# Two chained attention layers on eight cores: a start with constant matmuls, an earlier projection, another order of roundings, and a constant written by DMA

## The chip, the cores and the metric

The kernel runs as one program on the 8 cores of one Trainium2 chip. Cores 0 to 3 are on one die, 4 to 7 on the other. The time is the device time in microseconds (us) of the slowest core. The cores don't speak to each other, so each runs its own course, and the last to end sets the time.

TensorE is written PE here, VectorE DVE, ScalarE ACT, GpSimd POOL, and SyncE, which issues the DMAs, SP.

## The reference

Two layers of full self-attention follow each other over 4 images of 256 channels and 64 x 64 positions (n = 4096), all in float32. Cut to what matters:

```python
# layer 0
q = conv1x1(x, Wq0, bq0); k = conv1x1(x, Wk0, bk0); v = conv1x1(x, Wv0, bv0)   # 64 channels each
energy = einsum('bcn,bcm->bnm', q, k)                       # 4096 x 4096
att = softmax(energy.reshape(b, hw * hw))                   # over the whole matrix
x = gamma0 * conv1x1(einsum('bcm,bmn->bcn', v, att), Wo, bo) + x
# layer 1
q, k = Wq1 x + bq1, Wk1 x + bk1     # 32 channels;   v = Wv1 x + bv1   # 256 channels
attention = softmax(einsum('bdi,bdj->bij', q, k), axis=-1)
x = gamma1 * einsum('bcj,bij->bci', v, attention) + x
```

## The kernel before

Two cores share an image. Each holds the whole image, 8 chunks (NC) of 512 positions, as `xs` (128 partitions, chunk, 2 channel halves, 512). Products keep more digits than TensorE's fast format by a split in two: a value is rounded (`xhi`, `phi`, `w0_hi`, made by ACT mostly) and the remainder is formed by a subtraction (`xlo`, `plo`, `w0_lo`, made by DVE or POOL), and each product is the sum of three: hi times hi, lo times hi, hi times lo. A projection of one chunk is therefore six matmuls of 128x512 (3 products, 2 channel halves), recorded in the trace as L506: four that read `xhi` and two that read `xlo`. In the trace `xhi` and `xlo` are called `phi` and `plo`, since they share memory.

**The start, layer 0's projections.** SP issues the loads: `xs` chunk 0, the weights `w0raw` (part of `att` in the trace), the per-channel constants `pc`, `xs` chunk 1, the identity matrix `ident`, then the other six chunks. DVE rounds the weights (L1120) and forms their remainder (L1122). ACT rounds chunk n with `input0(n)` (L841), and rounds q and k out of PSUM (L855, L858) once the chunk's six q/k matmuls are done. DVE forms the remainders of q and k in `low0(n)` (L1127, three operations). Every engine follows one list, `ORDER0`, made by `order_of_projections`. QK_HI, QK_LO and VALUES are projections on PE; ENERGY i is a block of q times k products (L556, four matmuls of 512 columns fill two banks), and DVE moves it out of PSUM (L1153). Energy block 0 needs `low0(0)`. On DVE the remainders of chunks 0 and 1 stand ahead of `low0(0)`, a fixed order in the code. The three parts of a loop turn that the change and the prediction touch are these (before):

```python
for n in range(XBUF - 2):         # ScalarE, ahead of the list: chunks 0 and 1
    input0(n)
...
if n + 2 < XBUF:                  # ScalarE, behind the q and k roundings of chunk n
    input0(n + 2)
```

**The middle, layer 0's attention.** A ring of 21 places holds exponentiated blocks. There are 128 blocks (BLOCKS); block i is rounded into `phi` (L894 on ACT, L1209 on DVE, L1067 on POOL), its remainder into `plo` (L1225 on DVE, L1081 on POOL), and PE multiplies it by the values in `attend0(i)` (L575, four matmuls). From block 109 on the rounding goes round ACT, POOL, DVE in turn (`hi_on`), and DVE forms every remainder. In this last part PE also projects finished chunks out with float32 matmuls (`project_out`, L595), and SP loads the image again into `xs` as its ring places come free (L463).

**The constant.** Layer 1's energies take two extra rows of ones, `ks[K1:K1R]` (partitions 96 and 97, 4096 columns). POOL writes them with a memset (L1075) at block ONES_AT = 111, between its roundings of blocks 110 and 113, once all energies of layer 0 have been computed, since `ks` is read by them.

**Layer 1** projects, computes row maxima, exponentiates and multiplies by values in 4 chunks of queries (QC), and adds the result to `xs`.

Of the kernel before, what the change touches and what calls it, by code (L numbers as in the profile page):

```python
# [30 lines left out]
P = 128  # L31
# [23 lines left out]
          + [(IN_VALUES, s) for s in range(2, VALUES_PLACES)] + [(IN_WEIGHTS, 0)])  # L55
RING = len(PLACES)
AHEAD = RING - 2
E_AHEAD = AHEAD + 2
EBUF = 3
EBANK = 2  # L60
# [11 lines left out]
MOVE_AT = 4  # L72
SHARES_AT = BLOCKS - AHEAD + 6
FOLD_AT = 2 * P
ONES_AT = BLOCKS - AHEAD + 2
WO_AT = {BLOCKS - 18: 0, BLOCKS - 13: 3, BLOCKS - 12: 4, BLOCKS - 8: 5, BLOCKS - 6: 6, BLOCKS - 4: 1, BLOCKS - 2: 2}
WO_ORDER = list(WO_AT.values()) + [NC - 1]
WO_BANK = {0: 2, 3: 4, 4: 6, 5: 4, 6: 6, 1: 4, 2: 6, NC - 1: 2}
# [43 lines left out]
def order_of_projections():  # L122

    steps = []
    for n in range(NC + 1):
        if n < NC:
            steps += [(QK_HI, n), (QK_LO, n)]
        if n >= 1:
            steps += [(VALUES, n - 1), (ENERGY, 2 * n - 2)]
        if n < NC:  # L130
            steps.append((LOW, n))
        if n >= 1:
            steps.append((ENERGY, 2 * n - 1))
        if n >= 2:
            steps.append((TURN, n - 2))
    return steps
# [68 lines left out]
def build(nc, x, weights, wo0, percol, ident_d, out):  # L205
    ctx = ExitStack()
    with ctx:
        def sb(name, shape, dt):
            return ctx.enter_context(nc.sbuf_tensor(name, shape, dt))
# [17 lines left out]
        def zacc(n):  # L227

            return att[:, n * 3 * WIDE:(n * 3 + 1) * WIDE]
# [27 lines left out]
        bqk1 = sb("bqk1", [P, 1], F32)  # L257
        bv1 = sb("bv1", [P, CT], F32)
        bv1g = sb("bv1g", [P, CT], F32)
        ones = sb("ones", [P, 1], F32)  # L260

        rmax = sb("rmax", [P, BLOCKS], F32)
        lane_max = sb("lane_max", [P, NC], F32)
# [185 lines left out]
        @block.sync  # L449
        def _(sp):  # L450
            sp.dma_start(xs[:, 0, :, :], x[:, 0, :, :]).then_inc(x_loaded[0], 16)
            sp.dma_start(w0raw, weights[:, 0:W0]).then_inc(w0_loaded, 16)
            sp.dma_start(pc[:], percol).then_inc(pc_loaded, 16)
            for n in range(1, NC):
                sp.dma_start(xs[:, n, :, :], x[:, n, :, :]).then_inc(x_loaded[n], 16)
                if n == 1:
                    sp.dma_start(ident[:], ident_d).then_inc(ident_loaded, 16)
            sp.dma_start(w1raw, weights[:, W0:W0 + W1]).then_inc(w1_loaded, 16)
            sp.dma_start(wo0s[:], wo0).then_inc(wo_loaded, 16)

            for n in range(NC):
                sp.wait_ge(*lo_done(last_block((IN_X, n))))
                sp.dma_start(xs[:, n, :, :], x[:, n, :, :]).then_inc(x_again[n], 16)  # L463

            def z_over(n):

                sp.wait_ge(z_scale, z_count(n))
                sp.dma_start(z_dram[n], rzg[:, n, :]).then_inc(z_out, 16)
                sp.wait_ge(z_out, 16 * (n + 1))
                if n >= 2:  # L470

                    sp.wait_ge(y_ready, (n - 1) * CT)
                sp.dma_start(zrow[:, n % 2, :],
                             z_dram[n].rearrange("q t -> (q t)").partition_broadcast(P)).then_inc(z_in, 16)

            def store(n):
                for k in range(CT):

                    sp.wait_ge(y_ready, n * CT + k + 1)
                    sp.dma_start(out[:, n, k, :], xs[:, n, k, :]).then_inc(out_stored, 16)  # L480

            z_over(0)
            z_over(1)
            store(0)
            z_over(2)
            store(1)
            z_over(3)
            store(2)
            store(3)

            sp.wait_ge(out_stored, 16 * QC * CT)

        @block.tensor
        def _(pe):
            mm = nc.tensor.matmul


            pe.wait_ge(w0_rounded, 1)

# [258 lines left out]
            def sum_over_keys(n, bank):  # L758
                pe.wait_ge(sum_halves, n + 1)
                for q in range(TPC):  # L760
                    last = mm(ps[:, bank, q:q + 1], zacc(n)[:, q * P:(q + 1) * P], ones[:], start=True, stop=True)
                last.then_inc(sum_keys, 1)

            products = ((phi, 0), (phi, 1), (plo, 0))
# [61 lines left out]

            pe.wait_ge(rows_in, 1)
            pe.wait_ge(unit_free, UNITS)
            pe.wait_ge(ones_set, 1)
            energies1(0, 0)  # L830
            for n in range(QC):
                chunk1(n, n == QC - 1)
# [2 lines left out]
        def _(act):  # L835
# [8 lines left out]
                act.wait_ge(p0_turned, n + 1)  # L844
                nc.scalar.copy(v_low[:, cols(n)], ps[:, turn_bank(n), :]).then_inc(p0_vout, 1)

            for n in range(XBUF - 2):
                input0(n)

            act.wait_ge(pc_loaded, 16)  # L850
            for piece, n in ORDER0:
                if piece == QK_LO:
# [8 lines left out]
                    if n == 0:  # L861
                        act.wait_ge(ident_loaded, 16)
                        nc.scalar.copy(ident_r[:], ident[:]).then_inc(ident_rounded, 1)
                    if n + 2 < XBUF:
                        input0(n + 2)
                elif piece == VALUES:

                    act.wait_ge(p0_v, n + 1)
# [4 lines left out]
                        last = nc.scalar.activation(dst[:, n % 2, :], ps[:, 1, :], ACT.Identity,  # L873
                                                    bias=pc[:, BV0:BV0 + 1])
                    last.then_inc(p0_vhi, 1)
                    if n + XBUF < NC:
                        input0(n + XBUF)
                elif piece == TURN:
                    copy_turned(n)
# [141 lines left out]
        def _(pool):  # L1021
# [38 lines left out]
            for i in range(BLOCKS):  # L1060
                if hi_on(i) == ON_POOL:
                    pool.wait_ge(s0_exp, i + 1)
                    if i >= SLOTS:
# [2 lines left out]
                    settled(pool)  # L1066
                    nc.gpsimd.tensor_scalar(phi[:, i % SLOTS, :], ring(i), 1.0, 0.0,  # L1067
                                            ALU.mult, ALU.add).then_inc(hi_pool, 1)
                if i == ONES_AT:

                    pool.wait_ge(s0_energy, BLOCKS)
                    pool.wait_ge(*hi_done(max(j for j in range(i) if hi_on(j) == ON_POOL)))
                    pool.wait_ge(*lo_done(max(j for j in range(i) if lo_on_pool(j))))
                    settled(pool)
                    nc.gpsimd.memset(ks[K1:K1R, :].bitcast(F32), 1.0).then_inc(ones_set, 1)  # L1075
                    pool.wait_ge(ones_set, 1)
                if lo_on_pool(i):

                    pool.wait_ge(*lo_done(i - 1))
# [399 lines left out]
```

## Time and profile before

| | us |
|---|---|
| median of 3 runs | 621.66 (621.44 to 621.87) |
| profiled execution, its own time | 622.41 |
| its span on the slowest core (core 0) | 620.6 |
| spans of all cores | 618.5 to 620.6 |
| PE busy in the span | 582.1 |
| DVE busy in the span | 500.0 |
| ACT busy in the span | 487.2 |
| POOL busy in the span | 270.4 |

The span is counted from the first to the last instruction of a core; 1.8 us of the profiled time lie around it. Busy shares are averages over stages that have different limits, so each stage is read on its own: who waits for whom, and until when. Times in rows are us from the core's first instruction. The granted clock (PEclk) is a share of 2.4 GHz: 1.00 is the upper of TensorE's two levels, 0.50 the lower, 1.2 GHz. At the very start the column reads 1.00 although matmuls of 512 columns start 0.43 us apart, which is the lower level; at the upper one they start 0.23 us apart.

### The profile page before, as it was taken

How to read it: one execution, taken by the hardware profiler on the slowest of the kernel's cores; microseconds unless marked ns; L12 is line 12 of the kernel's file. 1: busy time of each engine (PE TensorE's matmuls, PEld its weight loads, DVE VectorE, ACT ScalarE, POOL GpSimd, SP SyncE). 2: the span in 40 equal slices, each digit the busy share in tenths (PEclk: the TensorE clock that was granted, in tenths of full speed). 3: DMA queues.
4: the chain of work that ended last, by engine and by line, in shares of the span. 5: the costliest groups of instructions: out<-in, count | busy, mean ns of one | idle time of the engine just before them, and what ended most of it. 6: DMA issues, size and time to landing. Idle time of an engine off the chain costs nothing.

```text
span 620.6 us, 7119 instructions; the slowest of 8 cores (618.5 to 620.6 us)
## 1 busy us (share of the span) xinstructions
PE 582.1 (94%) x2510; PEld 455.0 (73%) x2510; DVE 500.0 (81%) x629; ACT 487.2 (78%) x663; POOL 270.4 (44%) x124
## 2 busy tenths in 40 slices
PE   4998999999999999997998989899999999998996
PEld 3776777777777777765666878687788878886885
DVE  3798999999999999999889886867666778775334
ACT  4886999999999999998966545355788878885652
POOL 0862466656565666665225615655566610000000
PEclk9999999999999999997998999899999999999999
DMA  8200000000000000008100000000010001202000
GB/s 247 78 2 1 0 1 0 3 0 1 0 2 0 1 0 2 1 20 213 39 1 1 1 1 0 1 1 1 0 18 1 1 0 35 51 18 51 2 0 35
DMA packets 5364, 12.86 MB, mean 21 GB/s; under 512 B 1232, under 2 KB 1488, under 8 KB 5328
## 3 DMA queue, kind: packets, MB, share of 16 engines
q1 hardware_dynamic: 5328, 12.40, 7.6%
q8 instruction: 20, 0.33, 0.2%
q14 instruction: 16, 0.13, 0.1%
HBM read 10.29 MB, written 2.11 MB: 20 GB/s over the span
## 4 chain that ended last, share of the span: by engine, by line
PE 50%; ACT 30%; DVE 10%; issue 8%; DMA 1%; POOL 1%; SPq 0%; DVEq 0%; POOLq 0%
PE ps L743 27%; ACT phi L894 14%; ACT xs L886 6%; ACT ring_values L886 5%; PE ps L737 4%; PE ps L649 4%; PE ps L506 3%; PE ps L575 3%; ACT prob L886 3%; PE ps L556 2%; PE ps L595 2%; PE ps L702 2%; DVE plo L1349 2%; DVE xs L1251 1%; DVE first_neg L1257 1%
## 5 line engine op out<-in xcount | busy, mean ns | idle before, releaser
L575 PE MATMUL ps<-phi,v_low 128*128 128x512 f32 x256 | 108.6, 424 | 11.3 <-POOL plo L1081 7.3
L995 ACT ACTIVATE phi<-ps 128x1024 fp32r<-128x1024 f32 x64 | 65.6, 1025 | 65.8 <-PE ps L737 65.7
L1349 DVE TENSOR_TENSOR plo<-prob,phi 128x1024 fp32r<-128x1024 f32 x64 | 85.0, 1328 | 34.1 <-ACT prob L1002 34.1
L556 PE MATMUL ps<-ks,qs 128*128 128x512 f32 x256 | 102.6, 401 | 1.0 <-DVE v_low L1127 0.8
L575 PE MATMUL ps<-plo,v_low 128*128 128x512 f32 x256 | 102.0, 399 | 0.0
L556 PE MATMUL ps<-v_low,qs 128*128 128x512 f32 x256 | 101.2, 395 | 0.0
L1263 DVE TENSOR_REDUCE unit_neg<-ps 128x1 f32<-128x1024 f32 x48 | 58.7, 1223 | 47.6 <-PE ps L649 47.6
L1113 POOL TENSOR_TENSOR att<-att,prob 128x1024 f32<-128x1024 f32 x30 | 72.3, 2409 | 46.9 <-DVE plo L1349 46.9
L743 PE MATMUL ps<-phi,v_low 128*128 128x512 f32 x256 | 71.9, 406 | 3.7 <-DVE att L1411 1.9
L575 PEld LDWEIGHTS ps<-phi,v_low 128*128 128x128 f32 x256 | 49.0, 191 | 35.8 <-POOL plo L1081 17.9
L743 PE MATMUL ps<-phi,v_high 128*128 128x512 f32 x256 | 69.9, 396 | 0.0
L1081 POOL TENSOR_TENSOR plo<-xs,phi 128x1024 fp32r<-128x1024 f32 x21 | 50.6, 2410 | 43.5 <-DVE plo L1225 30.1
L1002 ACT ACTIVATE prob<-ps 128x1024 f32<-128x1024 f32 x64 | 65.3, 1021 | 0.0
L1153 DVE TENSOR_SCALAR_CACHE_REDUCE ring_values<-ps 128x1024 f32<-128x1024 f32 x50 | 60.5, 1220 | 5.1 <-PE ps L556 4.1
L1081 POOL TENSOR_TENSOR plo<-ring_values,phi 128x1024 fp32r<-128x1024 f32 x20 | 48.3, 2415 | 31.6 <-DVE plo L1225 17.7
L743 PEld LDWEIGHTS ps<-phi,v_low 128*128 128x128 f32 x256 | 49.4, 194 | 16.8 <-ACT phi L995 4.5
L1153 DVE TENSOR_SCALAR_CACHE_REDUCE xs<-ps 128x1024 f32<-128x1024 f32 x48 | 58.2, 1220 | 3.3 <-PE ps L556 2.5
L556 PEld LDWEIGHTS ps<-ks,qs 128*128 128x128 f32 x256 | 48.2, 188 | 14.6 <-DVE v_low L1127 1.7
L886 ACT ACTIVATE ring_values<-ring_values,neg_max 128x1024 f32<-128x1024 f32 x50 | 57.6, 1153 | 1.4 <-DVE neg_max L1163 1.4
L575 PEld LDWEIGHTS ps<-plo,v_low 128*128 128x128 f32 x256 | 49.1, 192 | 11.2 <-issue 1.7
L743 PEld LDWEIGHTS ps<-phi,v_high 128*128 128x128 f32 x256 | 48.0, 189 | 11.4
L556 PEld LDWEIGHTS ps<-v_low,qs 128*128 128x128 f32 x256 | 48.2, 188 | 10.6
(148 smaller groups left out, 1161.3 us busy)
## 6 DMA issues: line engine op xcount, KB each, us to landing
xs<-x_in SPq DMA_DIRECT2D x16, 512.0 KB, 6.2
y_out<-xs SPq DMA_DIRECT2D x8, 256.0 KB, 2.0
att<-z_dram SPq DMA_DIRECT2D x4, 256.0 KB, 5.9
att<-w_parts SPq DMA_DIRECT2D x1, 384.0 KB, 12.9
att<-w_parts SPq DMA_DIRECT2D x1, 256.0 KB, 5.4
wo0s<-w_o SPq DMA_DIRECT2D x1, 128.0 KB, 12.5
ident<-identity SPq DMA_DIRECT2D x1, 64.0 KB, 7.7
z_dram<-rzg SPq DMA_DIRECT2D x4, 2.0 KB, 2.5
```

What stands on the lines that cost most here:

```text
L556: last = mm(dst[:, j, :], qs[:, t * P:(t + 1) * P], k0[:, cols(n)], start=k0 is ks, stop=k0 is k0lo)
L575: last = mm(ps[:, n % 2, :], v0[:, 2 * u + j, :], part[:, i % SLOTS, j * BANK:(j + 1) * BANK], start=u == 0 and j == 0 and part is phi, st ...
L743: return mm(ps[:, 4 + k, :], v1(2 * u + j)[:, 0, lo, k * P:(k + 1) * P], part[:, u % SLOTS, j * BANK:(j + 1) * BANK], start=u == 0 and j = ...
L886: nc.scalar.activation(ring(i), ring(i), ACT.Exp, bias=neg_max[:, n:n + 1], accum_out=sums[:, i:i + 1]).then_inc(s0_exp, 1)
L894: nc.scalar.copy(phi[:, i % SLOTS, :], ring(i)).then_inc(hi_act, 1)
L995: nc.scalar.activation(phi[:, u % SLOTS, :].rearrange("p (k n) -> p k n", k=2), banks, ACT.Exp).then_inc(s1_hi, 1)
L1002: nc.scalar.activation(prob[:, u % SLOTS, :].rearrange("p (k n) -> p k n", k=2), banks, ACT.Exp).then_inc(s1_prob, 1)
L1081: nc.gpsimd.tensor_tensor(plo[:, i % SLOTS, :], ring(i), phi[:, i % SLOTS, :].bitcast(F32), ALU.subtract).then_inc(lo_pool, 1)
L1113: nc.gpsimd.tensor_tensor(zacc(n), zacc(n), prob[:, u % SLOTS, :], ALU.add).then_inc(s1_sum, 1)
L1153: nc.vector.tensor_scalar(ring(i).rearrange("p (j n) -> p j n", j=2), energy_banks(i), 1.0, None, ALU.mult, ALU.max, accum_out=rmax[:, i:i ...
L1263: nc.vector.tensor_reduce(unit_neg[:, g // GROUP % 2, i, w:w + 1], ps[:, bank:bank + 2, :].rearrange("p k n -> p (k n)"), AX.X, ALU.max, n ...
L1349: nc.vector.tensor_tensor(plo[:, u % SLOTS, :], prob[:, u % SLOTS, :], phi[:, u % SLOTS, :].bitcast(F32), ALU.subtract).then_inc(s1_lo, 1)
```

## The change

There are four edits.

1. `ones` becomes 128x64 instead of 128x1, and PE begins with 24 float32 matmuls of it by itself (64x64 out, L510 of the changed kernel) into a bank that nothing reads. They wait only for the memset of `ones`.
2. The value projection of chunk 0 stands directly behind its q and k on PE; before it stood behind chunk 1's q and k. The other chunks keep their places.
3. ACT rounds only chunk 0 ahead of the list. Chunks 1 and 2 are rounded behind chunk 0's q and k, chunks 3 and 4 behind chunk 1's. The rounding of chunk 4 no longer follows chunk 0's values.
4. POOL's memset and the waits around it are gone. SP copies `ones` into `ks[K1:K1R]` (2x64x64) with a DMA that waits for the last energy of layer 0 and stands ahead of the eight reloads of `xs`. The first energies of layer 1 wait for it.

```diff
@@ order_of_projections
+        if n == 0:
+            steps.append((VALUES, 0))
+        if n >= 2:
+            steps.append((VALUES, n - 1))
         if n >= 1:
-            steps += [(VALUES, n - 1), (ENERGY, 2 * n - 2)]
+            steps.append((ENERGY, 2 * n - 2))
@@ SyncE, behind the first loads
+            sp.wait_ge(consts_set, 1)
+            sp.wait_ge(s0_energy, BLOCKS)
+            sp.dma_start(ks[K1:K1R, :].bitcast(F32), ones[:]).then_inc(ones_set, 16)
@@ TensorE, first of all
+            pe.wait_ge(consts_set, 1)
+            for i in range(WARM_UP):
+                mm(ps[0:2 * N // P, 1, 0:2 * N // P], ones[:], ones[:], start=True, stop=True)
@@ ScalarE
-            for n in range(XBUF - 2):
-                input0(n)
+            input0(0)
...
-                    if n + 2 < XBUF:
-                        input0(n + 2)
+                    for ahead in {0: (1, 2), 1: (3, 4)}.get(n, ()):
+                        input0(ahead)
...
-                    if n + XBUF < NC:
+                    if 1 <= n < NC - XBUF:
                         input0(n + XBUF)
@@ GpSimd
-                if i == ONES_AT:
-                    pool.wait_ge(s0_energy, BLOCKS)
-                    pool.wait_ge(*hi_done(max(j for j in range(i) if hi_on(j) == ON_POOL)))
-                    pool.wait_ge(*lo_done(max(j for j in range(i) if lo_on_pool(j))))
-                    settled(pool)
-                    nc.gpsimd.memset(ks[K1:K1R, :].bitcast(F32), 1.0).then_inc(ones_set, 1)
-                    pool.wait_ge(ones_set, 1)
@@ VectorE
-        ones = sb("ones", [P, 1], F32)
+        ones = sb("ones", [P, 2 * N // P], F32)
```

The order of instructions on PE at the start, before the change; a wait in brackets names the semaphore, `p0_xhi` is ACT's rounding of a chunk:

```order
L506 MATMUL ps<-phi,w0 128x512 [waits p0_xhi,w0_rounded]
L506 MATMUL ps<-phi,w0 128x512
L506 MATMUL ps<-phi,w0 128x512 [waits w0_split]
L506 MATMUL ps<-phi,w0 128x512
L506 MATMUL ps<-plo,w0 128x512 [waits p0_xlo_first]
L506 MATMUL ps<-plo,w0 128x512
L506 MATMUL ps<-phi,w0 128x512 [waits p0_xhi]
L506 MATMUL ps<-phi,w0 128x512 x3
L506 MATMUL ps<-plo,w0 128x512 [waits p0_xlo_first]
L506 MATMUL ps<-plo,w0 128x512
L506 MATMUL ps<-phi,w0 128x512 x4
L506 MATMUL ps<-plo,w0 128x512 x2
```

The same place with the change:

```order
L510 MATMUL ps<-ones 64x64 [waits consts_set]
L510 MATMUL ps<-ones 64x64 x23
L520 MATMUL ps<-phi,w0 128x512 [waits p0_xhi,w0_rounded]
L520 MATMUL ps<-phi,w0 128x512
L520 MATMUL ps<-phi,w0 128x512 [waits w0_split]
L520 MATMUL ps<-phi,w0 128x512
L520 MATMUL ps<-plo,w0 128x512 [waits p0_xlo_first]
L520 MATMUL ps<-plo,w0 128x512
L520 MATMUL ps<-phi,w0 128x512 x4
L520 MATMUL ps<-plo,w0 128x512 x2
L520 MATMUL ps<-phi,w0 128x512 [waits p0_xhi]
L520 MATMUL ps<-phi,w0 128x512 x3
```

The six matmuls without a wait are chunk 0's values; they moved ahead of the six that wait for chunk 1's rounding.

ACT at the start, before (`phi<-xs` is a chunk's rounding, `qs` and `ks` are those of q and k, `att` and `vstack` those of the values):

```order
L841 CAST phi<-xs 128x1024 x2
L855 ACTIVATE qs<-ps,pc 64x512
L858 ACTIVATE ks<-ps,pc 64x512 x2
L863 CAST ident_r<-ident 128x128
L841 CAST phi<-xs 128x1024
L855 ACTIVATE qs<-ps,pc 64x512
L858 ACTIVATE ks<-ps,pc 64x512 x2
L841 CAST phi<-xs 128x1024
L873 ACTIVATE att<-ps,pc 128x512
L873 ACTIVATE vstack<-ps,pc 128x512
```

and with the change:

```order
L855 CAST phi<-xs 128x1024
L868 ACTIVATE qs<-ps,pc 64x512
L871 ACTIVATE ks<-ps,pc 64x512 x2
L876 CAST ident_r<-ident 128x128
L855 CAST phi<-xs 128x1024 x2
L886 ACTIVATE att<-ps,pc 128x512
L886 ACTIVATE vstack<-ps,pc 128x512
L868 ACTIVATE qs<-ps,pc 64x512
L871 ACTIVATE ks<-ps,pc 64x512 x2
L855 CAST phi<-xs 128x1024 x2
```

Chunk 1's rounding moved from ahead of chunk 0's q and k to behind them and behind the identity's.

POOL in the last blocks of layer 0's attention, before:

```order
L1081 TENSOR_TENSOR plo<-xs,phi 128x1024
L1067 TENSOR_SCALAR phi<-xs 128x1024
L1075 MEMSET ks 2x4096
L1067 TENSOR_SCALAR phi<-xs 128x1024
L1067 TENSOR_SCALAR phi<-prob 128x1024
```

and with the change:

```order
L1086 TENSOR_TENSOR plo<-xs,phi 128x1024
L1080 TENSOR_SCALAR phi<-xs 128x1024 x2
L1080 TENSOR_SCALAR phi<-prob 128x1024
```

Between the roundings of blocks 110 and 113 nothing is left.

## Rows read from the trace of the kernel before

**Rows 1.** Spans of the cores, and mean granted clock.
```profile
core 0: 620.6 us, clock 0.986
...
core 3: 618.8 us, clock 0.989
core 4: 620.1 us, clock 0.989
```

**Rows 2.** Chain that ended last, core 0, at the start: start, us, what.
```profile
11.24 5.49 PE ps L506 x12
...
22.65 1.19 PE ps L556 x4
```

**Rows 3.** Core 0 in time: start, us, engine, line, operation, [idle before].
```profile
6.57 0.43 DVE L1120 CAST w<-att 128x512 fp32r<-128x512 f32 x1 [5.70 <-DMA att<-w_parts]
...
8.92 1.21 PE L506 MATMUL ps<-plo,w 128*128 128x512 f32 x2
...
11.10 0.68 ACT L855 ACTIVATE qs<-ps,pc 64x512 fp32r<-64x512 f32 x1
...
13.20 0.74 DVE L1127 SCALAR_TENSOR_TENSOR qs<-ps,pc,qs 64x512 fp32r<-64x512 f32 x1 [0.61 <-ACT ks L858]
13.39 1.04 ACT L841 CAST phi<-xs 128x1024 fp32r<-128x1024 f32 x1
...
13.96 1.53 DVE L1127 SCALAR_TENSOR_TENSOR v_low<-ps,pc,ks 64x512 fp32r<-64x512 f32 x2
...
16.53 0.52 PE L556 MATMUL ps<-ks,qs 128*128 128x512 f32 x1
...
19.43 0.62 PE L506 MATMUL ps<-plo,w 128*128 128x512 f32 x2
```

**Rows 4.** The same view of core 3.
```profile
7.75 0.43 DVE L1120 CAST w<-att 128x512 fp32r<-128x512 f32 x1 [6.87 <-DMA att<-w_parts]
...
15.87 0.50 PE L556 MATMUL ps<-ks,qs 128*128 128x512 f32 x1 [1.36 <-DVE v_low L1127]
```

**Rows 5.** The same view of core 4.
```profile
7.29 0.43 DVE L1120 CAST w<-att 128x512 fp32r<-128x512 f32 x1 [6.42 <-DMA att<-w_parts]
...
16.55 0.39 PE L556 MATMUL ps<-ks,qs 128*128 128x512 f32 x1
```

**Rows 6.** The same view of core 7, chunk 1's q and k, then chunk 0's values.
```profile
11.90 1.20 PE L506 MATMUL ps<-phi,w 128*128 128x512 f32 x4 [2.85 <-ACT phi L841]
...
14.18 1.91 PE L506 MATMUL ps<-phi,w 128*128 128x512 f32 x4
```

**Rows 7.** Core 7 in stretches: length, PE busy (count), PEclk, DMA share, GB/s.
```profile
13.00:14.00 1.00, 0.94 (x3) 0.50 0.90 274
```

**Rows 8.** Core 0 in stretches, the same columns.
```profile
51.00:53.00 2.00, 1.17 (x6) 1.00 0.00 0
...
55.00:57.00 2.00, 0.77 (x6) 1.00 0.00 0
```

**Rows 9.** Core 4 in time, DVE, POOL and PE, blocks 110 to 114.
```profile
282.59 3.03 DVE L1209 CAST phi<-xs 128x1024 fp32r<-128x1024 f32 x1
...
289.78 0.68 DVE L1209 CAST phi<-xs 128x1024 fp32r<-128x1024 f32 x1
...
281.56 3.52 POOL L1075 MEMSET ks<- 2x4096 f32 x1
285.29 1.23 POOL L1067 TENSOR_SCALAR phi<-xs 128x1024 fp32r<-128x1024 f32 x1 [0.22 <-ACT xs L886]
...
287.64 0.50 PE L575 MATMUL ps<-phi,v_low 128*128 128x512 f32 x1 [3.24 <-DVE plo L1225]
```

**Rows 10.** Core 0 in time, float32 matmuls (two records for each).
```profile
56.38 0.46 PE L566 MATMUL ps<-ident,lane_max 128*128 128x128 f32 x2 [1.23 <-DVE lane_max L1158]
...
294.06 1.88 PE L595 MATMUL ps<-att,wo0s 128*128 128x512 f32 x4
```

**Rows 11.** DMA issues on the page: count, KB each, median us to landing.
```profile
z_dram<-rzg SPq DMA_DIRECT2D x4, 2.0 KB, 2.5
```

More of the change, by code:

```diff
@@ L57 @@
 AHEAD = RING - 2
+WARM_UP = 24
 E_AHEAD = AHEAD + 2
@@ L74 @@
 FOLD_AT = 2 * P
-ONES_AT = BLOCKS - AHEAD + 2
 WO_AT = {BLOCKS - 18: 0, BLOCKS - 13: 3, BLOCKS - 12: 4, BLOCKS - 8: 5, BLOCKS - 6: 6, BLOCKS - 4: 1, BLOCKS - 2: 2}
@@ L760, in sum_over_keys @@
                 for q in range(TPC):
-                    last = mm(ps[:, bank, q:q + 1], zacc(n)[:, q * P:(q + 1) * P], ones[:], start=True, stop=True)
+                    last = mm(ps[:, bank, q:q + 1], zacc(n)[:, q * P:(q + 1) * P], ones[:, 0:1], start=True, stop=True)
                 last.then_inc(sum_keys, 1)
@@ L828, in _ @@
             pe.wait_ge(unit_free, UNITS)
-            pe.wait_ge(ones_set, 1)
+            pe.wait_ge(ones_set, 16)
             energies1(0, 0)
```

## The prediction

> **What bounds the kernel now.** I read the spans of all cores first, because the slowest sets the time: core 0 ends at 620.6 us, core 4 at 620.1, core 3 at 618.8 [rows 1]. Next comes the chain of waits at the two places that the change touches, then the order of time around them.
>
> At the start of core 0 the chain is twelve matmuls, 11.24 to 16.73 [rows 2]: chunk 1's q and k, then chunk 0's values. They start 0.46 us apart on average (5.49 / 12), which is TensorE's lower clock level. Energy block 0 starts at 16.53 [rows 3]. Core 4 has the same picture, first energy at 16.55 [rows 5]. On core 3 PE had already come to the upper level and was done sooner; its first energy, 15.87, waited 1.36 us for DVE's remainders [rows 4]. So two paths end close together there: PE at its low level, and DVE's `low0(0)`. From the first energy to 22.65 DVE's moves and remainders set the pace, and then PE [rows 2]; PE and later ACT run full up to the last blocks of layer 0, so I count whatever the first energy gains or loses as gained or lost at the end.
>
> In the last blocks of layer 0 a stall stands out: PE waits 3.24 us for block 111's remainder [rows 9]. Ahead of it DVE's rounding of block 111 took 3.03 us, where block 114's takes 0.68. It began at 282.59, one us into POOL's memset, and ended at 285.62, 0.54 behind the memset's end at 285.08. The rounding got nowhere while POOL wrote.
>
> **The memset, taken away: a gain.** The rounding falls from 3.03 to 0.68, so DVE is 2.35 us earlier at block 111. Blocks 111 to 114 follow on DVE back to back, and what POOL does beside them (its rounding of block 113, 1.23 us [rows 9]) is released earlier as well and meets the same subtraction as before. The bounds of the gain: 3.24 if PE's whole wait goes, 0 if the rounding runs into POOL's next operation instead. I take 2.35, the difference of the two rows. The Trainium skill, GPSIMD Engine Reference, section Key points, says that GpSimd shares its SBUF interfaces with VectorE and contends with some of its instructions. It agrees with the 3.03 against 0.68; it adds that subtractions with two inputs suffer too, which speaks for part of the conflict staying.
>
> **The DMA in its place: nothing.** A small DMA lands 2.5 us after its issue [rows 11]. This one is needed only at layer 1's first energies, far behind. SP has it ahead of the eight reloads, and it waits for the last energy of layer 0. The first reload waits for the remainder of block 107, which comes later than that energy (PE runs energies 21 blocks ahead). The reloads are wanted only after layer 0's last block. If that cover were gone, the price would be one issue, under 2.5 us.
>
> **ACT's order and the first energy: a loss on some cores.** For the upper level I count on core 0. The remainder pair of chunk 0's q and k starts at 8.92 as before, since it waits for DVE, and takes 0.62 instead of 1.21 [rows 3], so PE is done at 9.54, 0.59 sooner. But now ACT rounds q, k and the identity before chunk 1. From the start of q's rounding to the end of the next chunk's it takes 11.10 to 14.43, 3.33 us [rows 3]. Chunk 1 is thus rounded at 9.54 + 3.33 = 12.87; before it was 11.20, just ahead of PE's 11.24 [rows 2]. On DVE nothing changes place: chunk 1's remainder stands ahead of `low0(0)`. From chunk 1's rounding at 11.20 to the end of `low0(0)` at 15.49 (13.96 + 1.53) it took 4.29, of which 0.61 was a wait for k [rows 3] that is gone, so 3.68. With 0.03 to hand over, the first energy can start at 12.87 + 3.68 + 0.03 = 16.58, against 16.53. Moving the values away freed PE, but DVE has become the last to end, at the same time.
>
> Counted from the weights' rounding on DVE at 6.57 [rows 3] this path is 10.0 us long, and it no longer hangs on chunk 1's landing. Where the weights land late it loses. Core 4: 7.29 + 10.0 = 17.3 against 16.55, +0.75 [rows 5]. Core 3: 7.75 + 10.0 = 17.75 against 15.87, +1.9 [rows 4]. Core 0: +0.05.
>
> Other moves are covered. Chunk 0's six value matmuls lie between 9.54 and 12.87, where PE waits anyway. ACT's two value roundings (0.68 each, like q's) now precede chunk 1's q and k, whose remainders DVE takes up only behind its first move out of PSUM. Chunk 3's rounding comes later for POOL, whose remainder of it is wanted only two turns of the list on. If that cover were gone, the two value roundings would cost 1.4.
>
> **The constant matmuls and the clock: a loss again.** They begin within the first us, right behind the memset of `ones`. Each is two records, 48 in all. Four records of 512 columns take 1.88 at the upper level, 0.47 each [rows 10], which is 0.92 ns a column; 64 columns give 0.06, and 0.12 at the lower level. 48 records take 5.6 us at the lower one and end by 6.6, ahead of the first real matmul (core 0 has its rounded weights at 7.0 [rows 3]). The other bound is the 128-column pair, 0.46 for two [rows 10]: 48 records of 0.23 would end at 12.0. The first is nearer in kind, records back to back, and I take it.
>
> They should bring the upper level for chunk 0. I doubt that it stays. Between the values' end (about 10.9) and the first energy at 16.6 PE has six matmuls, 1.4 us of work in 5.7. On core 7 PE sat idle for 2.85 us, did four matmuls at the upper level and was then at the lower one: PEclk 0.50, and the same four matmuls took 1.91 instead of 1.20 [rows 6, 7]. Against it: on core 0, with PE busy 1.17 and 0.77 us of 2, the level stayed [rows 8]. The new stretch is emptier than those, so I take a fall. Then the first energy's four matmuls cost 0.20 more each (0.43 less 0.23), 0.8 us. Twenty-four matmuls lie between its start and that of energy block 3, 6.1 us later (16.53 to 22.65 [rows 2, 3]); at the lower level they would take 10.3, late by up to 4.2. The level was back after the twelve matmuls of 5.49 us on core 0 [rows 2], so about half of these is slow: twelve at 0.43 and twelve at 0.23 are 7.9, late by 1.8. Between 0.8 and 1.8 I take 1.5.
>
> **The sum**, core by core, in spans. Core 0: 620.6 + 0.05 + 1.5 - 2.35 = 619.8. Core 3: 618.8 + 1.9 + 1.5 - 2.35 = 619.85. Core 4: 620.1 + 0.75 + 1.5 - 2.35 = 620.0. The slowest is 0.6 below 620.6. The profiled execution took 622.41, 1.8 around its span and 0.75 above the median of 621.66; I take the difference to the median: 621.1.
>
> **The rivals.**
> - *The clock stays up*, as in [rows 8], or the weights land earlier: without the 1.5 the slowest core ends at 618.5, 2.1 below, 619.5. For it: the gaps of about 2 us that would remain are shorter than core 7's 2.85. The Trainium skill, TensorE: Matmul & The Clock Gate, section Why this matters for your kernels, advises warming the engine up with matmuls and keeping idle gaps between them short. By that advice the constant matmuls do their work and the level holds, and the time is the one just given.
> - *The constant matmuls overrun.* If they end at 10.0, between the 6.6 and the 12.0, core 4's first real matmul, ready at 7.7 (its weights' rounding ends 7.72 [rows 5]), starts 2.3 late: 621.1 + 2.3 = 623.4, slower. It decides for slower once they end 7.7 + 1.8 = 9.5 us in. Against it: weight loads of 64 columns should hide as those of 128 do behind longer ones.
> - *The stall finds another cause.* POOL's rounding of block 113 starts two us sooner, against DVE's rounding of 111 or its remainder, and the 2.35 is not gained: 623.4. Against it: DVE's rounding starts at 282.59 and needs 0.68, and exponentials for block 113 are only then being finished.
> - *It does nothing*: PE stays at its lower level all through the start, the constant matmuls counting for nothing. It then costs 0.6 more at chunk 0's pair, 621.7. I hold it within the forecast's range.
>
> **How the numbers follow.** Forecast (with the last case) 0.43, its own range 620.2 to 622.9; clock stays up 0.35; overrun 0.12; stall stays 0.10. A measurement of this kernel can tell about 0.2%, 1.24 us, from no change. Faster than 620.4 are the first rival and a little of the forecast, 0.41; slower than 622.9 the other two and a little of it, 0.23; the rest, 0.36, is between. The range reaches down to 619.0, below the first rival, and up to 622.9, and leaves out most of the two dear cases.
>
> **What the profile would show.** The memset gone and DVE's rounding of block 111 at about 0.7; PE's wait at block 111 under 1 us. Constant matmuls over by about 6.6 us, chunk 0's matmuls 0.23 apart. ACT's rounding of chunk 1 at about 11.8 instead of 10.15 on core 0. PE waiting for DVE's `low0(0)` before the first energy, which starts 10.0 after the weights' rounding, and its matmuls 0.43 apart. The forecast is wrong if these are 0.23 apart, if the constant matmuls run beyond 8 us, or if DVE waits elsewhere at block 111.

## The result and the profile after

The changed kernel is slower: 624.32 us against 622.68 of the kernel before on the same chip (medians of 13 runs each). Ratios and mean spans in this document leave out the runs in which a die was in its slow state. The ratio is 1.0024 with a 95% interval of 1.0015 to 1.0034, so about 1.5 us more. The forecast was 621.1, that is 0.6 less than before, and at most 622.9. The profiled execution took 623.69, its slowest core 621.9.

Spans of the cores after the change:

```profile
core 0: 619.7 us, clock 0.987
...
core 3: 621.9 us, clock 0.984
core 4: 618.1 us, clock 0.987
```

Core 4 is 2.0 us shorter than before [rows 1]; core 3, among the shortest before, is now the longest. I read the places of the prediction first. The end of layer 0's attention on core 4, DVE, POOL and PE in time:

```profile
281.89 0.69 DVE L1214 CAST phi<-xs 128x1024 fp32r<-128x1024 f32 x1
...
282.61 4.34 DVE L1230 TENSOR_TENSOR plo<-xs,phi 128x1024 fp32r<-128x1024 f32 x3
282.62 2.13 POOL L1080 TENSOR_SCALAR phi<-xs 128x1024 fp32r<-128x1024 f32 x1 [1.91 <-ACT xs L899]
...
285.87 0.50 PE L589 MATMUL ps<-phi,v_low 128*128 128x512 f32 x1 [0.78 <-DVE plo L1230]
...
289.58 0.51 PE L589 MATMUL ps<-phi,v_low 128*128 128x512 f32 x1 [1.38 <-DVE plo L1230]
```

DVE's rounding of block 111 takes 0.69 instead of 3.03, and the wait of 3.24 is gone [rows 9]. Two waits follow: the 0.78 is new, the 1.38 was there before, as this row of the kernel before shows:

```profile
292.50 0.50 PE L575 MATMUL ps<-phi,v_low 128*128 128x512 f32 x1 [1.39 <-DVE plo L1225]
```

POOL's rounding of block 113 starts 0.01 behind DVE's subtraction and takes 2.13 instead of 1.23 [rows 9], so part of the conflict stayed. PE's row at 289.58 was at 292.50 before, 2.92 later; 0.73 of that is the earlier first energy of this core (15.82 against 16.55), so the end gave 2.2. This part came as forecast. So the loss is at the start. Core 0, all engines in time (start, us, engine, line, operation, idle before):

```profile
0.99 5.38 PE L510 MATMUL ps<-ones 128*64 128x64 f32 x48 [0.99 <-DVE ones L1122]
...
6.33 0.43 DVE L1125 CAST w<-att 128x512 fp32r<-128x512 f32 x1 [5.39 <-DMA att<-w_parts]
...
11.81 1.99 ACT L855 CAST phi<-xs 128x1024 fp32r<-128x1024 f32 x2
12.88 1.23 DVE L1185 TENSOR_TENSOR plo<-xs,phi 128x1024 fp32r<-128x1024 f32 x1 [4.27 <-ACT phi L855]
...
13.88 2.44 POOL L1038 TENSOR_TENSOR plo<-xs,phi 128x1024 fp32r<-128x1024 f32 x1 [13.43 <-ACT phi L855]
14.02 2.33 DVE L1189 TENSOR_SCALAR gbo<-pc 128x2 f32<-128x2 f32 x1
...
16.38 0.74 DVE L1132 SCALAR_TENSOR_TENSOR qs<-ps,pc,qs 64x512 fp32r<-64x512 f32 x1
...
18.72 0.79 PE L570 MATMUL ps<-ks,qs 128*128 128x512 f32 x1 [3.09 <-DVE v_low L1132]
```

The odd row is the one for `gbo`: a multiplication of two elements a partition takes 2.33 us. It starts at 14.02, just into POOL's subtraction for chunk 2 (13.88), and ends with it (16.35 against 16.32). `low0(0)`, at 16.38 and after, is late by that, and so is the first energy. Core 4 in the same execution is the control:

```profile
5.53 0.43 DVE L1125 CAST w<-att 128x512 fp32r<-128x512 f32 x1 [4.59 <-DMA att<-w_parts]
...
12.08 1.22 DVE L1185 TENSOR_TENSOR plo<-xs,phi 128x1024 fp32r<-128x1024 f32 x1 [4.27 <-ACT phi L855]
...
13.22 0.22 DVE L1189 TENSOR_SCALAR gbo<-pc 128x2 f32<-128x2 f32 x1
...
13.33 2.37 POOL L1038 TENSOR_TENSOR plo<-xs,phi 128x1024 fp32r<-128x1024 f32 x1 [12.88 <-ACT phi L855]
...
13.48 0.74 DVE L1132 SCALAR_TENSOR_TENSOR qs<-ps,pc,qs 64x512 fp32r<-64x512 f32 x1
...
15.82 0.50 PE L570 MATMUL ps<-ks,qs 128*128 128x512 f32 x1 [1.72 <-DVE v_low L1132]
```

There `gbo` starts 0.11 us ahead of POOL and takes 0.22. The first energy comes 10.29 after the weights' rounding (15.82 less 5.53); on the other seven cores it is 12.4 to 12.9. In the kernel before, ACT rounded chunk 1 ahead of q and k and chunk 2 behind them, so DVE was through with `gbo` about two us before POOL began. Its core 0:

```profile
12.37 0.22 DVE L1184 TENSOR_SCALAR gbo<-pc 128x2 f32<-128x2 f32 x1
...
14.51 2.37 POOL L1025 TENSOR_TENSOR plo<-xs,phi 128x1024 fp32r<-128x1024 f32 x1 [14.06 <-ACT phi L841]
```

No core's `gbo` took over 0.23 there.

Then the clock. Stretches of core 0 and of core 4: length, busy time (count) of PE, PEld, DVE, ACT, POOL, PEclk, DMA share, GB/s.

```profile
core 0: us, PE busy (x) PEld busy (x) DVE busy (x) ACT busy (x) POOL busy (x), PEclk, DMA share, GB/s
...
18.70:23.00 4.30, 4.28 (x10) 3.41 (x11) 2.12 (x4) 1.05 (x2) 3.89 (x3) 0.50 0.11 39
...
core 4: us, PE busy (x) PEld busy (x) DVE busy (x) ACT busy (x) POOL busy (x), PEclk, DMA share, GB/s
...
18.70:23.00 4.30, 4.22 (x19) 2.90 (x17) 4.22 (x6) 3.61 (x6) 4.07 (x3) 1.00 0.14 52
```

Core 0 runs its first energies at the lower level, 10 matmuls where core 4 does 19. From the first energy to block 3's it needs 7.8 us, the seven cores with a held `gbo` 7.1 to 8.1, core 4 6.1, as all cores did before (6.0 to 6.1).

By stage, in the two profiled executions (us, mean of the eight cores, starts of PE's rows):

| | before | after |
|---|---|---|
| first energy starts | 16.30 | 18.31 |
| from the first energy to layer 0's last energy | 259.36 | 260.33 |
| from layer 0's last energy to the core's end | 343.95 | 341.6 |

That is +2.0, +1.0 and -2.4. The last row is uneven after the change: 340.0 to 340.7 on four cores, 342.9 to 343.0 on cores 2, 3, 4 and 6. These have a lower level in layer 1's projections; core 3, and below it core 0, which has not, in the columns shown above:

```profile
330.00:334.00 4.00, 2.83 (x15) 2.25 (x13) 3.92 (x6) 2.52 (x5) 1.71 (x1) 0.84 0.00 0
334.00:338.00 4.00, 3.93 (x18) 3.28 (x17) 3.92 (x6) 2.38 (x3) 2.38 (x1) 0.73 0.01 2
```

```profile
330.00:334.00 4.00, 2.74 (x15) 1.97 (x15) 3.89 (x6) 2.94 (x4) 2.36 (x1) 1.00 0.00 0
334.00:338.00 4.00, 3.30 (x20) 2.75 (x20) 3.95 (x6) 2.74 (x3) 2.40 (x1) 1.00 0.01 2
```

The three cores that end last, 2, 3 and 6, have both: a held `gbo` and this lower level. Core 4 has the level alone and ends first. In the kernel before, all eight cores have a lower level between 334 and 340 (PEclk 0.55 to 0.85), so not all of the -2.4 need come from the memset; e1 below measures the memset by itself.

### The profile page after: what moved, and what is told of

Its sections match the earlier page's. It is cut to its first block, busy times and chain, and to the rows that moved or that the text cites. A ratio compares the mean times of both kernels' runs of the same rounds, so it can differ in the third digit from the quotient of the medians.

```text
span 621.9 us, 7213 instructions; the slowest of 8 cores (618.1 to 621.9 us)
## 1 busy us (share of the span) xinstructions
PE 583.3 (94%) x2558; PEld 457.4 (74%) x2558; DVE 500.8 (81%) x629; ACT 486.7 (78%) x663; POOL 268.4 (43%) x123
## 3 DMA queue, kind: packets, MB, share of 16 engines
HBM read 10.29 MB, written 2.11 MB: 20 GB/s over the span
## 4 chain that ended last, share of the span: by engine, by line
PE 49%; ACT 30%; DVE 11%; issue 8%; DMA 1%; POOL 1%; DVEq 0%; SPq 0%; POOLq 0%; ACTq 0%
PE ps L757 27%; ACT phi L907 14%; ACT xs L899 6%; ACT ring_values L899 5%; PE ps L751 4%; PE ps L663 4%; PE ps L570 3%; PE ps L520 3%; ACT prob L899 3%; PE ps L716 2%; PE ps L589 2%; PE ps L609 2%; DVE plo L1354 2%; DVE xs L1256 1%; DVE first_neg L1262 1%
## 5 line engine op out<-in xcount | busy, mean ns | idle before, releaser
L570 PEld LDWEIGHTS ps<-v_low,qs 128*128 128x128 f32 x256 | 48.7, 190 | 10.8
L899 ACT ACTIVATE xs<-xs,neg_max 128x1024 f32<-128x1024 f32 x48 | 56.1, 1171 | 0.6 <-DVE neg_max L1168 0.6
L757 PEld LDWEIGHTS ps<-phi,v_high 128*128 128x128 f32 x256 | 48.0, 189 | 10.8
```

Of the source, the lines that this page charges most:

```text
L570: last = mm(dst[:, j, :], qs[:, t * P:(t + 1) * P], k0[:, cols(n)], start=k0 is ks, stop=k0 is k0lo)
L757: return mm(ps[:, 4 + k, :], v1(2 * u + j)[:, 0, lo, k * P:(k + 1) * P], part[:, u % SLOTS, j * BANK:(j + 1) * BANK], start=u == 0 and j = ...
L899: nc.scalar.activation(ring(i), ring(i), ACT.Exp, bias=neg_max[:, n:n + 1], accum_out=sums[:, i:i + 1]).then_inc(s0_exp, 1)
```

## The experiments

Theory: `gbo`, held by POOL's subtraction, costs 2.1 us; the clock's fall at the first energies about 1; ACT's new order the rest of the start's loss; the memset's removal gives 2.4. Rivals: the DMA or the constant matmuls are what costs, or a held `gbo` only hides a wait that would be there anyway. All ratios are to the kernel before on the same chip, with 95% intervals; the experiments ran on three chips, so two of them are compared through their ratios. "Mean span" is the mean over all cores. It is 619.4 to 619.6 for the kernel before and 620.4 for the changed one, uncertain by 0.1 to 0.3, and by 0.25 to 0.7 for the experiments, which have fewer runs. So the change costs 0.8 to 1.0 in the mean core and 1.5 in the slowest.

**e1: edit 4 alone**, on the kernel before.

```
-  (GpSimd) memset(ks[K1:K1R, :], 1.0), its waits
+  (SyncE)  wait_ge(s0_energy, BLOCKS); dma_start(ks[K1:K1R, :], ones[:])
```

> The kernel before, with edit 4 alone (the constant by DMA, no memset on GpSimd). Theory (the loss lies at the start, the end gains): DVE's rounding of block 111 falls from about 3.0 to 0.7 us, PE's wait there goes, and every core ends 1.8 to 2.7 us sooner; the time is 2.0 to 2.7 us under before, about 620.3. Rival (the DMA in its place costs, and is what made the changed kernel slow): less than 1 us under before, or above it.

Ratio 0.9959 (0.9947 to 0.9972), 2.6 us less; mean span 616.9. Its core 4 at block 111:

```profile
282.00 0.69 DVE L1204 CAST phi<-xs 128x1024 fp32r<-128x1024 f32 x1
```

The theory holds: the whole gain that was expected of the end is there with the DMA in place, so the DMA has no cost that shows.

**e2: edits 1 to 3 alone**, the changed kernel with the memset instead of the DMA.

```
+  (GpSimd) memset(ks[K1:K1R, :], 1.0), its waits
-  (SyncE)  dma_start(ks[K1:K1R, :], ones[:])
```

> The changed kernel with the memset back on GpSimd: edits 1 to 3 alone. Theory: the loss is whole at the start, so the time is that of the changed kernel plus what the end gave: 3.5 to 4.5 us above before, about 626.5. The small multiplication gbo on DVE again takes 2.3 us on the cores where it starts behind GpSimd's subtraction of chunk 2. Rival (the parts interact at the end): under 2.5 us above before.

Ratio 1.0051 (1.0038 to 1.0063), 3.2 us more; mean span 622.9. `gbo` takes 2.32 to 2.37 on all eight cores, and the cast behind the memset 3.03 again (core 4):

```profile
286.36 3.51 POOL L1086 MEMSET ks<- 2x4096 f32 x1
287.39 3.03 DVE L1220 CAST phi<-xs 128x1024 fp32r<-128x1024 f32 x1
```

That lies between the 3.5 to 4.5 expected and the rival's 2.5. With e1 it sums to +0.6, against +1.5 measured for all edits; each ratio is uncertain by 0.8, so what is missing neither shows an interaction nor excludes one.

**e3: `gbo` earlier on DVE**, in the changed kernel.

```
   (DVE) xlo(0)
+        gbo
         xlo(1)
-        gbo
         low0(0)
```

> The changed kernel with one DVE instruction of two elements (gbo) moved from behind chunk 1's remainder to between the remainders of chunks 0 and 1, where GpSimd isn't yet at work. Theory (gbo is held for as long as GpSimd's subtraction of chunk 2 runs): gbo takes 0.2 us, the first energy starts about 2.1 us sooner on seven cores, and the time is 2 to 3 us under the changed kernel, 1 to 1.5 under before, near 621.5. Rival A (the next DVE instruction, low0's first, is held in gbo's place): the first energy stays where it is, and the time is that of the changed kernel within 0.5 us. Rival B (the clock's fall at the first energies is most of the loss): the first energy is sooner, but the energies spread as before and under 1 us is gained.

Ratio 0.9991 (0.9980 to 1.0002): 2.1 us under the changed kernel, mean span 618.2 (2.2 under). Against the kernel before that is 0.6, less than the 1 to 1.5 expected. First energies start at 16.7 on average instead of 18.3. Core 0:

```profile
7.83 0.22 DVE L1189 TENSOR_SCALAR gbo<-pc 128x2 f32<-128x2 f32 x1
...
16.61 0.79 PE L570 MATMUL ps<-ks,qs 128*128 128x512 f32 x1 [1.18 <-DVE v_low L1132]
```

Rival A is out: `low0(0)` isn't held in `gbo`'s place. From the first energy to block 3's it still takes 7.2 to 7.7 us on five cores, so the clock's share stays, as rival B has it, but it is the smaller one.

**e9: GpSimd waits instead.** DVE's order is that of the changed kernel.

```
   (GpSimd)
+  wait_ge(consts_set, 2)       # gbo done
   for n in range(XLO_FIRST, XBUF): input0(n)
```

> The changed kernel with one wait more on GpSimd: its first subtraction (chunk 2's remainder) waits until VectorE's gbo is done; VectorE's order is untouched. Theory (gbo is held by GpSimd's running subtraction, not by its own operands or place): gbo takes 0.2 us, VectorE reaches low0(0) about 2.1 us sooner than in the changed kernel, the first energy starts 10.3 to 10.5 after the weights' rounding instead of 12.4, and the time is that of e3, 2 us under the changed kernel. Rival (gbo is slow for where it stands, or low0's first is held instead): gbo or the first of low0 still takes over 2 us and the time is that of the changed kernel.

Core 0, DVE, POOL and PE in time:

```profile
12.83 0.22 DVE L1190 TENSOR_SCALAR gbo<-pc 128x2 f32<-128x2 f32 x1
...
13.08 0.74 DVE L1133 SCALAR_TENSOR_TENSOR qs<-ps,pc,qs 64x512 fp32r<-64x512 f32 x1
13.13 2.36 POOL L1038 TENSOR_TENSOR plo<-xs,phi 128x1024 fp32r<-128x1024 f32 x1 [12.69 <-DVE gbo L1190]
...
13.84 1.53 DVE L1133 SCALAR_TENSOR_TENSOR v_low<-ps,pc,ks 64x512 fp32r<-64x512 f32 x2
...
15.42 0.51 PE L570 MATMUL ps<-ks,qs 128*128 128x512 f32 x1 [1.72 <-DVE v_low L1133]
```

Ratio 0.9992 (0.9980 to 1.0004), mean span 618.4, as e3. `gbo` takes 0.22 on all cores, and the first energy starts 10.29 after the weights' rounding here, 10.3 to 10.8 on all eight. One wait on an engine that has time shows the cause: POOL's running subtraction held DVE's instruction. The same subtraction does not hold `low0(0)`, which reads PSUM: 0.74 and 1.53 beside it, as ever [rows 3].

**e4: no constant matmuls**, else the changed kernel.

```
-            for i in range(WARM_UP):
-                mm(ps[0:2 * N // P, 1, 0:2 * N // P], ones[:], ones[:], start=True, stop=True)
```

> The changed kernel without its 24 constant matmuls at the start (edit 1 gone, the rest kept). Theory (they are harmless and only bring the upper clock to chunk 0's projections): chunk 0's matmuls are 0.43 apart, q and k come 0.6 us later, and the first energy 0.6 us later: 0 to 0.6 us above the changed kernel. Rival A (they hold up the first projection or lower the clock later on): 0.5 to 2 us under the changed kernel. Rival B (they hold the clock through the start): over 1.5 us above it.

Ratio 1.0051 (1.0033 to 1.0070): 1.7 us above the changed kernel (mean span 621.4, 1.0 above). Core 0, PE:

```profile
5.93 2.07 PE L517 MATMUL ps<-phi,w 128*128 128x512 f32 x4 [5.93 <-DVE w L1122]
```

The four take 2.07; the changed kernel's core 0 took 1.46 for them. So the constants gain, by the ratios more than my 0.6 and at rival B's edge, though six runs leave that uncertain by about 1.3; rival A is out.

**e5: chunk 1 rounded first** on ACT, in e3.

```
-            input0(0)
+            for n in range(XBUF - 2): input0(n)
...
-                    for ahead in {0: (1, 2), 1: (3, 4)}.get(n, ()):
+                    for ahead in {0: (2,), 1: (3, 4)}.get(n, ()):
```

> The kernel of e3 (the changed one with gbo early), with ScalarE rounding chunk 1 ahead of chunk 0's q and k again, as before the change. Theory (edit 3 makes chunk 1's rounding, and behind it DVE's remainders, late): chunk 1 is rounded at its landing (about 10.3 instead of 12.1 at the start of the cast), the first energy starts near 15.6 instead of 16.7, and the time is about 1.1 us under e3, 1.7 under before. Rival (the order costs nothing, since ScalarE's q and k now come later by what chunk 1 comes sooner, and the clock makes all of the rest): the first energy stays at 16.5 to 17 and the time is that of e3 within 0.4 us.

Ratio 0.9969 (0.9955 to 0.9984), mean span 617.6: 1.4 us under e3 by the ratios, 0.6 by mean spans. The first energy starts at 16.0 on average, 15.15 to 16.49, instead of 16.7. The order costs, though four runs leave the size open: the difference is just clear of the intervals by the ratios, and not by mean spans. Chunk 1 landed at 10.6 on average and not at 10.3.

**e6: matmuls in the gaps**, in e3.

```
+            def keep_busy(times):
+                for _ in range(times):
+                    mm(ps[:, 7, :], w0_hi[:, 0:P], w0_hi[:, 0:BANK], start=True, stop=True)
...  behind chunk 0's values
+                        keep_busy(9)
...  behind chunk 1's q and k
+                        keep_busy(5)
```

> The kernel of e3 with 14 matmuls more on TensorE, whose result nothing reads: 9 of 512 columns behind chunk 0's values and 5 behind chunk 1's q and k, in the two gaps ahead of the first energy. Theory (the clock's fall costs 0.8 to 1.8 us at the first energies): the first energy starts where it did in e3 or up to 0.3 later, its matmuls are 0.23 apart, the stretch from it to the last energy of layer 0 falls from about 260.3 to 259.4 us on every core, and the time is 0.8 to 1.2 us under e3. Rival A (VectorE's moves set the pace there and the clock is covered): no difference to e3. Rival B (the extra matmuls overrun their gaps): the first energy starts over 1 us later and the time is above e3.

Ratio 0.9971 (0.9961 to 0.9981), mean span 617.4. Core 0 from 16 to 22 us, first in e3, then in e6:

```profile
16.00:22.00 6.00, 5.39 (x14) 4.31 (x15) 3.77 (x6) 3.50 (x5) 3.61 (x3) 0.56 0.68 230
```

```profile
16.00:22.00 6.00, 5.91 (x26) 4.55 (x25) 4.63 (x8) 5.12 (x7) 3.84 (x2) 1.00 0.66 227
```

From the first energy to block 3's it takes 6.1 on all eight cores, against up to 7.7 in e3. The clock's fall there costs 1.25 us by the ratios, 0.8 by mean spans. To layer 0's last energy the profiled gain is smaller: 259.5 against 260.0 in the mean, since cores 5 and 6 still need 260.3 and 260.1. The first energy itself starts 0.1 later than in e3 on average; on cores where the level falls before chunk 0 is done, the extra matmuls overrun their gap (core 0 17.77).

**e7: `low0(0)` ahead of chunk 1's remainder**, in e3.

```
   (DVE)   xlo(0), gbo
+          low0(0)
           xlo(1)
-          low0(0)
   (PE)    QK_HI 1
+          ENERGY 0
           QK_LO 1
-          ENERGY 0
   (ACT)   ident's rounding behind chunks 1 and 2
```

> The kernel of e3 with VectorE forming the remainders of chunk 0's q and k ahead of chunk 1's remainder, TensorE's first energy between the two parts of chunk 1's q and k, and ScalarE's rounding of the identity behind those of chunks 1 and 2. Theory (VectorE's fixed order, chunk 1's remainder first, is what made ScalarE's new order cost): the first energy starts near 14.5 instead of 16.7; VectorE's later work is pulled forward by at most 2 us, and the time is 0.5 to 2 us under e3. Rival (the second chunk's q and k set the pace from the third energy block on, and they come later now): the first energy is sooner, block 3's is not, and the time is that of e3 or up to 1 us above.

Ratio 1.0004 (0.9994 to 1.0013), 0.8 above e3; mean span 618.5. The first energy starts at 14.0 on average, but block 3's is no sooner, as the rival has it. Why is in two rows of core 0:

```profile
13.94 2.37 POOL L1038 TENSOR_TENSOR plo<-xs,phi 128x1024 fp32r<-128x1024 f32 x1 [13.49 <-ACT phi L855]
...
14.20 3.20 DVE L1185 TENSOR_TENSOR plo<-xs,phi 128x1024 fp32r<-128x1024 f32 x1
```

DVE's subtraction has come into the place that `gbo` had: 3.20 instead of 1.23, again until POOL is through (16.31) and its own 1.1 on top. The other half of chunk 1's q and k waits for it. I missed it a second time.

On seven cores it is so. On core 6 DVE came first, by 0.25, and there it is POOL that is held, 3.21 instead of 2.37:

```profile
13.20 1.23 DVE L1185 TENSOR_TENSOR plo<-xs,phi 128x1024 fp32r<-128x1024 f32 x1
...
13.45 3.21 POOL L1038 TENSOR_TENSOR plo<-xs,phi 128x1024 fp32r<-128x1024 f32 x1 [13.01 <-ACT phi L855]
```

Core 6 reaches block 3 at 21.9, the others at 22.9 to 25.2, and it is the shortest of the eight, 616.2 against 617.9 to 621.1.

**e8: the constant matmuls alone**, on e1.

```
+            for i in range(WARM_UP):
+                mm(ps[0:2 * N // P, 1, 0:2 * N // P], ones[:], ones[:], start=True, stop=True)
```

> The kernel of e1 (before, with the constant by DMA) with the 24 constant matmuls at the start and nothing else: values and ScalarE's order as before. Theory (the constants are good where TensorE has little idle time behind them): chunk 0's matmuls are 0.23 apart, the twelve matmuls ahead of the first energy take 2.8 to 4 us instead of 5.5, the first energy starts at 15.4 to 16 on every core, and the time is 0.3 to 1 us under e1. Rival (the clock falls behind them, at the twelve matmuls or the first energies, and takes it back): the time is that of e1 within 0.3 us, or above.

Ratio 0.9947 (0.9934 to 0.9960), 619.71 us; mean span 616.6. It is 0.75 us under e1 by the ratios, 0.3 by mean spans, which the intervals can't tell from nothing. The first energy starts at 16.3 on average, no sooner than in e1 (16.1), where 15.4 to 16 was expected. On core 0 the level falls within chunk 1's q and k all the same: four matmuls take 1.91 behind them against 1.17 at chunk 0, and PE is again the last to end.

```profile
6.59 1.17 PE L514 MATMUL ps<-phi,w 128*128 128x512 f32 x4 [0.60 <-ACT phi L849]
...
11.45 1.41 PE L514 MATMUL ps<-phi,w 128*128 128x512 f32 x4 [2.63 <-ACT phi L849]
...
13.73 1.91 PE L514 MATMUL ps<-phi,w 128*128 128x512 f32 x4
```

**e10: e5 and e6 together**, with 4 and 9 matmuls in the gaps.

```
+                        keep_busy(4)     # behind chunk 0's values
+                        keep_busy(9)     # behind chunk 1's q and k
```

> The kernel of e5 (gbo early, chunk 1 rounded first) with matmuls that keep TensorE at work in the gaps, as in e6: 4 of 512 columns behind chunk 0's values, 9 behind chunk 1's q and k. Theory (the two losses that remain, order and clock, are separate and add): the first energy starts at 15.4 to 16.2, the stretch from it to the last energy is 259.4, and the time is 0.5 to 1 us under both e5 and e6, near 620, at or under e8. Rival (the extra matmuls push chunk 1's q and k, or the last energy's stretch is set by something else): the time of e5.

Ratio 0.9971 (0.9959 to 0.9982), mean span 617.05: 0.4 to 0.5 under e5 and e6 in the mean, none in the ratio. The expectation fell. All cores need 6.0 to 6.1 from the first energy to block 3's, 0.75 less than e5 in the mean, but the first energy starts 0.45 later than in e5, at 16.5 on average. On cores 0, 3, 5 and 7, where the weights' rounding starts late (7.2 to 7.6), PE goes without a wait from the nine extra matmuls into the first energy, so there the filling holds it up. Core 0:

```profile
15.36 2.20 PE L517 MATMUL ps<-w 128*128 128x512 f32 x9
17.40 0.39 PE L579 MATMUL ps<-ks,qs 128*128 128x512 f32 x1
```

**e11: matmuls in layer 1's gaps too**, on e10.

```
+                        for _ in range({4: 9, 10: 16}.get(k, 0)):
+                            mm(ps[:, v1_bank(n) + 1, C:2 * C], w1_hi[:, 0:P], w1_hi[:, 0:C], start=True, stop=True)
                         first_unit(i, j)
```

> The kernel of e10 with 25 matmuls of 256 columns more in layer 1's projections, 9 ahead of the fifth and 16 ahead of the eleventh first unit, where TensorE waits 1.1 and 1.9 us for VectorE and the clock falls on about half of the cores. Theory (a fall there costs as it does at the start, and is averted in the same way): no core has a lower level between 325 and 345 us, and the time is 1 to 2 us under e10. Rival (VectorE sets the pace there and TensorE's level is covered, or the matmuls overrun): the time of e10, or above it.

Ratio 0.9940 (0.9928 to 0.9952), 619.27 us; mean span 615.8. It is the lowest of all, but its interval overlaps that of e8, 0.9947. It is 1.9 us under e10 (1.3 in the mean). Core 0 between 328 and 334 us, in e10 and in e11:

```profile
328.00:334.00 6.00, 4.73 (x20) 3.80 (x20) 5.90 (x8) 2.97 (x4) 2.87 (x2) 0.72 0.00 0
```

```profile
328.00:334.00 6.00, 5.29 (x34) 4.56 (x33) 5.89 (x9) 3.73 (x5) 2.57 (x2) 1.00 0.00 1
```

In e10 cores 0, 4 and 7 have the lower level there. On all eight cores of e11 this stretch and the one from 338 to 346 read 1.00.

**e12: chunk 0's values late again**, in e3.

```
-        if n == 0:
-            steps.append((VALUES, 0))
-        if n >= 2:
+        if n >= 1:
             steps.append((VALUES, n - 1))
```

> The kernel of e3 (the changed one with gbo early) with edit 2 undone: chunk 0's values again behind chunk 1's q and k on TensorE. Theory (the place of the values is of no account by itself, since VectorE's remainders end last, and it fills the gap in front of the first energy, so that the clock falls less): the first energy starts as in e3 or up to 1 us later, and the time is that of e3 within 0.6 us. Rival (the early values are what helps in the change): over 1 us above e3.

Ratio 0.9988 (0.9979 to 0.9996), mean span 618.6: that of e3 within the intervals. The first energy starts 1.2 later on average (17.9), and it is 6.0 to 6.6 to block 3's instead of up to 7.7. Edit 2 by itself has no worth that shows here: the earlier first energy is largely given back on the way to block 3 (0.7 in the mean).

## Why the prediction was wrong, step by step

**The memset taken away, 2.35: right.** The cast fell from 3.03 to 0.69, core 4's rows give 2.2, and e1 alone gained 2.6 us. That POOL's rounding of block 113 meets the subtraction as before was not quite so: it now starts behind it and is itself held, 2.13.

**The DMA, nothing: right** (e1).

**ACT's order: right as far as it went.** On core 0 chunk 1's rounding starts at 11.81, where the working had 12.87 for its end and so, less 1.04 for the cast, 11.8. From the weights' rounding to the first energy I had 10.0; it is 10.29 on core 4 and on core 0 of e9. But the weights' landing is no property of a core: core 4, with 7.29 before [rows 5], had 5.53 after. I had given each core its landing of one execution, where any core may have any of 5.1 to 7.7.

**"On DVE nothing changes place", 3.68 from chunk 1's rounding to the end of `low0(0)`: this step failed.** On core 0 DVE takes up chunk 1 at 12.88, and the first energy starts at 18.72, 5.84 later; on core 4 the same is 3.74, against my 3.71. The difference is `gbo`, 2.33 instead of 0.22 on seven of eight cores, which I didn't name at all: nothing changed place on DVE, but POOL's subtraction of chunk 2 did, since ACT rounds chunk 2 straight behind chunk 1. It used to start about two us behind `gbo` and now starts just ahead of it. I asked of POOL only whether its remainders come late, not whom it disturbs while it runs. e3 and e9, two remedies on two engines, give 2.1 and 2.0 us back. The evidence was before me: the rounding that got nowhere while POOL wrote [rows 9]. The Trainium skill, GPSIMD Engine Reference, section Key points, speaks of contention with DVE instructions that have two SBUF inputs as well as with those in a 2-port mode; e7's 3.20 against 1.23 agrees for the first kind. In the runs such an instruction stands until POOL's has ended.

**The constant matmuls, harmless: right in time, probably too small in worth.** They end at 6.37 on core 0 (6.6 forecast). I credited them with the 0.59 of chunk 0's pair; without them the kernel is 1.0 to 1.7 slower (e4). On the old order their worth does not show (e8).

**The clock's fall, 1.5 between 0.8 and 1.8: right mechanism, a little large.** From the first energy to block 3's, the start's loss is 1.2 on average in the profiled executions, 1.0 of it left at layer 0's last energy; e6 puts it at 0.8 to 1.25. The held `gbo` made PE's gap longer (3.09 before the first energy of core 0), but e3 has the fall without it.

**The sum.** -0.6 forecast, and 2.1 for `gbo` make +1.5, which is the measured difference. So exact a sum is partly luck: the other terms were off by some tenths each, and the mean core lost only 0.8 to 1.0, the rest lies in the spread between the cores. Of that spread I had nothing but the landings of one execution; layer 1's clock, with 2.8 us between cores of the changed kernel that have the lower level there and those that don't (342.9 against 340.1), I left out. The rival on the slower side, overrunning constants, was the wrong one.

What stays open: what within the start makes e4's 1.0 to 1.7, how much of e1 and e2 would add up with more runs, and which kernel would join e8 with e11's matmuls in layer 1; it wasn't tried. An e7 in which POOL waits for DVE's subtraction wasn't tried either.

## What to carry to other kernels

An instruction's time depends on what runs beside it, so when a change moves work of one engine, list what each other engine does in the new window, small instructions too: two elements held the whole kernel for 2.1 us. Where GpSimd works on SBUF next to a chain on VectorE, have it wait until the chain's SBUF-only instructions are through (e9), or put these where GpSimd is idle (e3). Fill idle gaps on TensorE with no more than fits on the core where the data land last: where it didn't fit, it held up the first energy (e6's core 0, four cores of e10).

## What the runs showed of the hardware

- A VectorE instruction whose tensors all lie in SBUF stood still while a GpSimd instruction ran: 0.22 became 2.33 (multiplication of 128x2), 0.68 became 3.03 (cast), 1.23 became 3.20 (subtraction). One that reads PSUM kept its time beside the same GpSimd instruction: 0.74 and 1.53. That it is the PSUM operand which spares it is not shown.
- A few tenths decide it, and in both directions: started 0.11 us ahead of GpSimd's instruction, the multiplication took 0.22; started 0.25 ahead, VectorE's subtraction kept its 1.23 and GpSimd's took 3.21 instead of 2.37 (e7, core 6).
- In layer 1 a lower clock on some cores, at two waits of 1.1 and 2.0 us for VectorE, cost 1.3 us in the mean over cores and 1.9 in the slowest; 25 matmuls that nothing reads took it away (e11). The Trainium skill, TensorE: Matmul & The Clock Gate, section Why this matters for your kernels, advises against long idle gaps between bursts of matmuls; here waits no longer than 1.1 and 2.0 us, with PE at work between them, did not keep the level up (PEclk 0.72 in e10).
